# Moving the second expert weights' fetch from the routing stage to the end of the mixing stage's loads

### Which function is being tuned?

```python
x = x + ga * attention(layernorm(x) * (1 + ca) + sa)
h = layernorm(x) * (1 + cb) + sb
scores = h @ gate_w.T + gate_b + bias
top_scores, top_idx = jax.lax.top_k(scores, 2)
gates = softmax(top_scores)
hid = silu(einsum('td,ehd->teh', h, w1) + b1)      # e = 8, h = 352, d = 512
y = einsum('teh,edh->ted', hid, w2) + b2
x = x + gb * einsum('ted,te->td', y, comb(gates, top_idx))
```

### What was edited?

`mix_and_gate` takes one more function and calls it once behind its loop of loads; `route` no longer takes or calls one. The function itself, `fetch_down`, is the same.

```diff
@@ mix_and_gate, block.sync
                 with sp.Fori(0, NT // BODY) as n:
                     for l in range(BODY):
                         load(n, l)
                     fetch(sp, n)
+                fetch_rest(sp)
@@ route, block.sync
                 sp.dma_start(idn[:], ident).then_inc(const_in, 16)
                 sp.dma_start(first_step[:], row_step).then_inc(const_in, 16)
-                fetch(sp)
                 sp.wait_ge(weights_done, B)
@@ build
             mix_and_gate(nc, x, o_dram, wo_t, gate_w_t, gate_b, gate_bias, ident, rows_bc, top_v, top_i,
-                         out, h2_dram, fetch_up)
+                         out, h2_dram, fetch_up, fetch_down)
             route(nc, top_v, top_i, before, experts, tile_start, slot_number, row_step, positions, ident,
-                  tile_expert, slot_token, slot_row, h2_dram, fetch_down)
+                  tile_expert, slot_token, slot_row, h2_dram)
```

More of the change, by code:

```diff
@@ L791, in mix_and_gate @@
 def mix_and_gate(nc, x, o_dram, wo_t, gate_w_t, gate_b, gate_bias, ident, rows_bc, top_v, top_i, out, h2_dram,
-                 fetch):
+                 fetch, fetch_rest):
     RX, RH, RT, RO, RP = 8, 4, 2, 8, 4
@@ L1024, in route @@
 def route(nc, top_v, top_i, before, experts, tile_start, slot_number, row_step, positions, ident, tile_expert,
-          slot_token, slot_row, h2_dram, fetch):
+          slot_token, slot_row, h2_dram):
     TILES = 3
```

### Where does the old version spend its time?

One profiled execution on the slowest core, in us unless ns is written; L12 is line 12 of the kernel. 1 busy time (PEld: TensorE's weight loads), 2 busy tenths in 40 slices (PEclk: granted clock), 3 DMA queues, 4 the chain that ended last, 5 costly groups with the idle time before them and its releaser, 6 DMA issues. The chain is left out here.

```text
span 2073.9 us, 49163 instructions
## 1 busy us (share of the span) xinstructions
PE 1895.8 (91%) x17520; PEld 1366.2 (66%) x17521; DVE 1510.5 (73%) x3313; ACT 1219.2 (59%) x2287; POOL 301.5 (15%) x340
## 2 busy tenths in 40 slices
PE   2999699999999999999999999959884599999996
PEld 0555378888888888888888888835453355555553
DVE  3555188888888888888888888837775566666665
ACT  0222189999999999999999999901112422222221
POOL 0000000001010000000000000000000145444553
PEclk7999889999999999999999999979985699999998
DMA  7443512121121121211211211045767155555554
GB/s 274 144 151 132 157 31 68 32 53 48 50 52 51 30 71 30 71 30 50 50 50 31 69 40 40 9 162 180 225 200 236 36 93 92 94 92 91 92 94 61
DMA packets 119231, 184.64 MB, mean 89 GB/s; under 512 B 19469, under 2 KB 70669, under 8 KB 116249
## 3 DMA queue, kind: packets, MB, share of 16 engines
q1 hardware_dynamic: 78072, 97.48, 16.9%
q0 software_dynamic: 20224, 46.74, 11.9%
q10 hardware_dynamic: 20736, 37.76, 5.1%
HBM read 116.63 MB, written 65.30 MB: 88 GB/s over the span
## 5 line engine op out<-in xcount | busy, mean ns | idle before, releaser
L747 PE MATMUL a_t<-a_idn,a_xs 128*128 128x128 f32 x4352 | 630.6, 277 | 3.9 <-ACT a_pt L686 2.0
L670 ACT ACTIVATE a_xs<-a_xs,a_mn 128x1664 f32<-128x1664 f32 (+15 forms) x512 | 613.4, 1199 | 25.5 <-DVE a_mn L621 22.1
L621 DVE CUSTOM_DVE_ANT_0 a_xs<-a_s,a_dist 128x1024 f32<-128x1024 f32 (+7 forms) x512 | 497.7, 982 | 118.2 <-PE a_s L722 115.7
L747 PEld LDWEIGHTS a_t<-a_idn,a_xs 128*128 128x128 f32 x4352 | 494.9, 141 | 108.9 <-issue 49.0
L722 PE MATMUL a_s<-a_kp,a_qp 128*128 128x512 f32 (+3 forms) x1280 | 448.3, 416 | 23.8 <-DMA a_qp<-q_dram 18.2
L686 ACT ACTIVATE a_pt<-a_t 128x512 f32<-128x512 f32 x704 | 409.0, 595 | 83.9 <-PE a_t L747 78.8
L631 DVE COPY a_pt<-a_t 128x512 f32<-128x512 f32 x384 | 264.1, 688 | 58.1 <-PE a_t L747 56.0
L759 PE MATMUL a_o<-a_pt,v_all 128*32 128x128 f32 x8704 | 290.9, 275 | 0.0
L759 PEld LDWEIGHTS a_o<-a_pt,v_all 128*32 128x32 f32 x8704 | 221.9, 109 | 61.7 <-issue 47.0
L722 PEld LDWEIGHTS a_s<-a_kp,a_qp 128*128 128x128 f32 x1280 | 205.5, 193 | 42.6 <-DVE a_mn L621 21.5
L621 DVE CUSTOM_DVE_ANT_0 a_xs<-a_s,a_dist,a_mn 128x1024 f32<-128x1024 f32 (+7 forms) x256 | 206.9, 808 | 1.1 <-PE a_s L722 1.0
(11 more groups left out here) (142 smaller groups left out, 1556.9 us busy)
## 6 DMA issues: line engine op xcount, KB each, us to landing
a_qp<-q_dram SPq DMA_DIRECT2D x256, 128.0 KB, 3.2
p_xt<-x SPq DMA_DIRECT2D x32, 256.0 KB, 3.2
q_dram<-p_hi ACTq DMA_DIRECT2D x32, 256.0 KB, 2.5
q_dram<-p_lo ACTq DMA_DIRECT2D x32, 256.0 KB, 2.8
a_kp<-k_dram SPq DMA_DIRECT2D x32, 256.0 KB, 5.9
o_dram<-a_os POOLq DMA_DIRECT2D x128, 64.0 KB, 1.8
g_ot<-o_dram SPq DMA_DIRECT2D x32, 256.0 KB, 3.5
g_xt<-x SPq DMA_DIRECT2D x32, 256.0 KB, 2.8
```

The source lines that it names most:

```text
L621: nc.vector.tensor_tensor_reduce(out=xs[:, n % XR, r, row:row + b - a], in0=sp_ps[hs % 2][:, 0:b - a], in1=dst[:, off + a:off + b], scale= ...
L670: nc.scalar.activation(xs[:, n % XR, r, a:b], xs[:, n % XR, r, a:b], ACT.Exp, scale=-1.0, bias=mn[:, n % XR, r, 1 + small:2 + small], accu ...
L747: last = nc.tensor.transpose(bank(n, b)[:, r * P:(r + 1) * P], xs[:, n % XR, r, b * P:(b + 1) * P], idn[:])
```

### How fast was the old version?

| what | value |
|---|---|
| time, median of 3 runs | 2074.01 us (2072.56 to 2074.69) |
| profiled execution: its time, its span | 2075.65 us, 2073.9 us |
| share of the span busy: PE, DVE, ACT, POOL | 91%, 73%, 59%, 15% |
| seven routing constants issued | 1571.34 to 1574.5 us |
| second weights and biases issued | 1574.57 to 1577.1 us |
| first input gather of the expert stage lands | 1639.6 us |

### What was predicted before the run?

It took routing to be bound by a chain of small VectorE steps, with the fetch off the path. Later last stores and routing loads summed to 3 to 8 us, likeliest 5: 2079 us, range 2073.5 to 2087 us.

### What happened to the run time?

The kernel now needs 0.87% more time.

| | before | after |
|---|---|---|
| median, lowest and highest of 4 runs each | 2074.35 us (2072.56 to 2076.88) | 2093.07 us (2088.20 to 2095.65) |
| profiled execution: its time, its span | 2075.65 us, 2073.9 us | 2092.21 us, 2090.4 us |

The ratio of after to before is 1.0087, with a 95% interval of 1.0065 to 1.0108. The change costs 18.7 us by the medians and 16.5 us between the two profiled executions.

What follows compares the result with a forecast made beforehand.

Steps and rivals of the forecast that it cites:

- nothing is gained in routing: Routing: the late fetch lands about 30 us before routing ends, so moving it forward takes nothing off the path.
- the fetch would end across the seam: Between mixing and routing: 39 to 46 us of DMA work would make the early fetch end between 1575 and 1582 us.
- the seven constants would land 1 to 4 us later: Start of routing: its seven small loads queue on SyncE behind the fetch, the last releasing VectorE; given 1 to 4 us.
- The step that failed: Last four tiles of mixing: TensorE's chain, 3.5 us a tile, hides most of the norm's longer waits for older stores.
- The term that did stand in the sum: End of mixing: ScalarE's last stores, 2.4 us each, share engines with long rows before the barrier; given 2 to 4 us more.

### Why was the prediction wrong?

**The outcome and its cause.** The kernel became 0.87% slower (2074.35 to 2093.07 us), all of it in the tail of mixing, the stretch from the last `w1` issue to routing's first load (35.0 to 53.2 us). The cause is that the early fetch of 9.3 MB in rows of 11 to 16 KB ran beside the mixing stage's stores in rows of 2 KB. The DMA engines served the two queues packet for packet (273 and 272 packets in 10 us), so the stores fell to 49 GB/s and landed after up to 23.5 us instead of 2.4 us. The stage needs those landings twice: in its ring of four buffers for the normed rows, where the norm of tile t+4 waits for the store of tile t, and at its closing barrier. In the changed kernel the whole loss came through the ring. The same fetch at the same place cut into rows of 8 KB brought the kernel to 2087.0 us and into rows of 2 KB to 2079.0 us, with the DMA engines as full as in the changed kernel, which shows the part that the length of the rows plays. The Trainium skill, in "DMA: Bandwidth & Descriptors", section "Queues, rings and completion order", says that each DMA engine takes turns between its queues by packet. The traces agree, if each row counts as a packet: the counts were equal with rows of 11 to 16 KB, with rows of 8 KB (276 to 283) and, as long as both queues moved packets, with rows of 2 KB (115 to 113 in one microsecond).

**That nothing is gained in routing: right.** In the kernel before, the fetch had landed some 30 us before the experts needed it. Routing took 62.5 us with the fetch in it and 62.0 us without.

**That the fetch would end across the seam, between 1575 and 1582 us, with 39 to 46 us of DMA work: missed by 3 us, and beside the point.** It landed at 1572 us, 35 us after its first issue. Its own end held up nothing. The prediction added up bytes and asked when they were through; the loss came from who was served in the meantime.

**That the seven constants would land 1 to 4 us later behind the fetch: wrong.** Routing began at 1589.6 us, when the fetch was over; VectorE's wait for them went from 4.95 to 4.42 us.

**The step that failed: that the 3.5 us a tile of TensorE's chain hides most of the norm's waits for older stores.** The prediction left them out of its sum, and they carried the whole loss. A store of normed rows issued beside the fetch landed after 15.6 to 23.5 us, so 13 to 21 us late, and the waits of the last four norms grew from 0.94 to 6.87 + 11.85 + 2.43 = 21.15 us, by 20.2 us. Of that 18.2 us reached the end of the stage: the chain hid 2 us. With eight buffers in place of four for the normed rows these waits were zero, the tail was 8.6 us shorter than in the changed kernel, and the kernel took 2082.6 us.

**The term that did stand in the sum: that the last stores land 2 to 4 us later ahead of the barrier. It came out at nothing, and its size was wrong too.** The wait at the barrier was 1.49 us before and after, because the other waits had pushed the end of the stage to 15 us behind the fetch. A run with the fetch held back until the last norm had begun showed what late stores cost at the barrier: no norm waited more than before, the barrier waited 21.5 us instead of 1.5 us, and the kernel took 2093.1 us. So lateness was put at 2 to 4 us where it was about 20 us, whichever wait met it.

**The sign that was there.** The trace of before has the same collision in small. The one store of normed rows issued beside each of the last two `w1` slices (1,408 KB, rows of 11 KB) landed after 6.9 and 7.2 us, against 2.4 us in the median. Issues from 1534 to 1539 us:

```profile
w<-w_t SPq DMA_DIRECT2D x1, 1408.0 KB, 7.2
...
h_dram<-g_hn ACTq DMA_DIRECT2D x1, 256.0 KB, 7.2
```

The second fetch is 9,088 KB, 6.5 times as much, in rows that are mostly longer. Single landings beside the existing fetch, instead of the median of thirteen, would have shown that one slice of 1.4 MB already makes a store over 4 us late, more than the prediction gave for 9.3 MB. They would not have given the size: most of that lateness is a first packet that moved 4 us after the issue, and with rows of 2 KB the same 9.3 MB made stores only 4.7 us late.

**What stays open.** With 2 KB rows the kernel is still 4.3 us slower than before. There the stores landed after 7.1 us instead of 2.4 us, because their first packets moved 3.4 to 4.0 us after the issue instead of 0.7 to 1.0 us and then took turns with the fetch. Why the first packets come late is not shown. A smaller fetch was not tried.

### What carries over to other kernels?

A fetch that nobody waits for is not free where someone else waits for stores. Before moving one, look up how long single small transfers took beside a similar fetch, list everything that waits for their landing (buffer rings and the closing barrier), and reckon that each of their packets waits for one of the long queue's, however long that is. If the fetch must stand there, cut it into rows no longer than the stores' rows: here that took three quarters of the harm away. Where the fetch stood before, in a stage of small VectorE steps with a single 256 KB store, its 29 us cost half a microsecond at most, although that store landed after 14.0 us instead of 4.5 us.

### What did the runs show of the hardware?

- Packets moved by SyncE's and ScalarE's queues while both had work: 273 to 272 with rows of 11 to 16 KB in 10 us, 276 to 283 with rows of 8 KB in 6 us, 115 to 113 with rows of 2 KB in 1 us. Turns of one packet each fit all three. Counts over a stretch in which one queue ran empty for a time mislead (1026 to 542 in 7 us with rows of 2 KB).
- With the fetch in rows of 2 KB under way, the first packet of a pair of stores moved 3.4 to 4.0 us after the issue, instead of 0.7 to 1.0 us with idle DMA engines. Beside the last `w1` slice of the kernel before it was 4 us. This delay comes on top of the turns; its cause was not looked for.
- The issue of a store on ScalarE took 5.39 us instead of 0.34 us when nine earlier stores were still under way. Its end, at 1564.3 us, is close to the time at which the oldest of them landed (issued at 1541.77 us, landed 23.0 us later, at 1564.8 us). A limit on what one queue may have outstanding would explain it; it was not tested. The delay then stands on the engine itself and not only in the queue.
- The DMA engines were busy at a share near 1.00 through the whole fetch, and yet moved 423 GB/s from 1545 to 1555 us and 319 GB/s from 1560 to 1570 us, with the same kind of rows on both queues. The slow stretch lies just ahead of the landing of the third slice of `w2`, which has 96 rows of 16 KB instead of 128, at about 1567 us. In the kernel before it does too: 213 GB/s from 1591 to 1594 us at a share of 0.97, with that slice landing at about 1599 us. Whether the 96 rows are the cause was not tested.
